# Starting the expert accumulator one tile ahead, with the image load put before the pack load, in an attention and mixture-of-experts block

**Trace summary.** One profiled execution on the slowest core, in us unless ns is written; L12 is line 12 of the kernel. 1 busy time (PEld: TensorE's weight loads), 2 busy tenths in 40 slices (PEclk: granted clock), 3 DMA queues, 4 the chain that ended last, 5 costly groups with the idle time before them and its releaser, 6 DMA issues. The chain is left out here.

```text
span 2562.2 us, 57736 instructions
## 1 busy us (share of the span) xinstructions
PE 2368.3 (92%) x20228; PEld 1451.3 (57%) x20228; DVE 1683.2 (66%) x4966; ACT 1887.6 (74%) x2967; POOL 1423.2 (56%) x1511
## 2 busy tenths in 40 slices
PE   3699999999999999999999975899999999999997
PEld 2334334334334433433433321799999999999897
DVE  4657677767867867876786665555556566665663
ACT  2587887787788788778878853677777777777775
POOL 2434436535535544653553523577777777777775
PEclk9799999999999999999999988899999999999998
DMA  4221222122112122222211332888888888888885
GB/s 80 62 51 39 51 61 51 51 52 61 50 43 60 51 51 63 51 51 50 62 50 31 86 122 101 297 294 298 293 312 323 312 297 313 296 318 312 293 304 198
DMA packets 174131, 380.64 MB, mean 149 GB/s; under 512 B 23220, under 2 KB 140676, under 8 KB 156180
## 3 DMA queue, kind: packets, MB, share of 16 engines
q1 hardware_dynamic: 155876, 349.55, 41.8%
q0 software_dynamic: 12912, 26.99, 2.9%
q10 hardware_dynamic: 5056, 0.42, 0.3%
HBM read 279.41 MB, written 47.48 MB: 128 GB/s over the span
## 5 line engine op out<-in xcount | busy, mean ns | idle before, releaser
L825 ACT ACTIVATE probs<-ps_s 128x1024 f32<-128x1024 f32 x1024 | 1008.0, 1023 | 210.7 <-PE ps_s L718 207.6
L1458 POOL TENSOR_TENSOR h_split<-h_f,h_split 128x256 f16<-128x256 f32 x828 | 561.6, 692 | 222.1 <-ACT h_f L1431 206.1
L1377 PE MATMUL ps_h<-m_xn_t,packs 128*128 128x256 f16 x4140 | 588.2, 273 | 3.3 <-DMA packs<-expert_pack 3.3
L1427 ACT ACTIVATE h_split<-ps_h,packs 128x256 f16<-128x256 f32 x828 | 392.0, 473 | 245.5 <-PE ps_h L1377 245.3
L731 PE MATMUL ps_o<-probs,v_aug 128*32 128x512 f32 x4096 | 547.0, 606 | 1.1 <-DVE o_sb L851 0.7
L1391 PE MATMUL ps_y<-packs,h_split 128*128 128x192 f16 x4968 | 545.3, 246 | 2.7 <-POOL h_split L1458 2.6
L1103 POOL TENSOR_TENSOR inv_norm<-sumsq,minus_half 128x16 f32<-128x16 f32 x128 | 380.5, 2973 | 273.8 <-DVE sumsq L1046 273.5
L1391 PEld LDWEIGHTS ps_y<-packs,h_split 128*128 128x128 f16 x4968 | 434.6, 97 | 23.4 <-POOL h_split L1458 4.8
L1377 PEld LDWEIGHTS ps_h<-m_xn_t,packs 128*128 128x128 f16 x4140 | 389.9, 98 | 34.4 <-issue 3.5
L1431 ACT ACTIVATE h_f<-ps_h,packs 128x256 f32<-128x256 f32 x828 | 386.0, 466 | 0.0
L718 PE MATMUL ps_s<-even 98*128 98x512 f16 x1024 | 299.2, 382 | 13.3 <-ACT probs L825 11.3
(11 more groups left out here) (224 smaller groups left out, 2803.5 us busy)
## 6 DMA issues: line engine op xcount, KB each, us to landing
packs<-expert_pack SPq DMA_DIRECT2D x138, 1635.0 KB, 8.0
even<-heads SPq DMA_DIRECT2D x192, 96.0 KB, 2.4
stacks_odd<-heads SPq DMA_DIRECT2D x192, 96.0 KB, 2.4
tile_rows<-sorted_rows SPq DMA_DIRECT2D x69, 200.0 KB
tokens<-in_x_dram SPq DMA_DIRECT2D x16, 768.0 KB, 5.5
y_in<-y_tokens SPq DMA_DIRECT2D x15, 768.0 KB, 4.4
out_dram<-y_out SPq DMA_DIRECT2D x15, 768.0 KB, 11.8
even<-heads SPq DMA_DIRECT2D x128, 48.0 KB
```

The lines of the kernel that those rows point to most:

```text
L825: act.activation(probs[:, u % PRING, :], ps_s[:, u % 2, :, :].rearrange("p f n -> p (f n)"), ACT.Exp).then_inc(s_probs, 1)
L1377: mm = pe.matmul(ps_h[:, (STEPS * tile + n) % HBUF, 0:TROWS], w1(par, slot, w, k), xn_t[0:rows_k, par, c, :], start=(i == 0), stop=(i == 4))
L1427: act.activation(h_split[:, (STEPS * tile + n) % HSPLIT, 0, :], ps_h[:, (STEPS * tile + n) % HBUF, 0:TROWS], ACT.Gelu, bias=bias1(par, slo ...
L1458: pool.tensor_tensor(h_split[:, (STEPS * tile + n) % HSPLIT, 1, :], h_f32[:, (STEPS * tile + n) % HBUF, :], h_split[:, (STEPS * tile + n) ...
```

**Starting point.**

| quantity | value |
|---|---|
| time, median of 3 runs | 2570.01 us (2563.9 to 2576.87) |
| time of the profiled execution | 2563.9 us |
| its span | 2562.2 us |
| busy over the span: PE, ACT, DVE, POOL | 92%, 74%, 66%, 56% |
| 1900 to 2200 us of the span: PE busy | 296.34 us of 300 |
| the same window: DVE, ACT, POOL busy | 181.93, 223.96, 225.92 us |
| the same window: granted clock, DMA share, rate | 1.00, 0.85, 312 GB/s |
| tiles between 1650 and 2500 us | 63, about 13.5 us each |

**Computes.**

```python
x = x + _L0_conv_ref(_ln_c(x), ...)                  # attention, heads of 24, 1024 tokens an image
t = _to_tokens(x)
# _L0_ffn_ref(_ln_t(t)):
scores = jnp.einsum('bsd,de->bse', x, gate_w) + gate_b
probs = jax.nn.softmax(scores, axis=-1)
topk_vals, topk_idx = jax.lax.top_k(probs, TOP_K)    # 2 of 4
...
masked = masked / (jnp.sum(masked, axis=-1, keepdims=True) + 1e-09)
h = jax.nn.gelu(jnp.einsum('bsd,edh->ebsh', x, w1) + b1[:, None, None, :], approximate=False)
y = jnp.einsum('ebsh,ehd->ebsd', h, w2) + b2[:, None, None, :]
out = jnp.einsum('bse,ebsd->bsd', masked, y)
t = t + out
```

**Modification.** The vector engine begins the accumulator of the next tile at step 9 (the tenth), where it began that of the tile itself at step 6. It waits there for both packs of the next tile; the first such start, for tile 0, lies ahead of the tiles. The add of the first expert (step 10) and the token cast (moved from step 11 to 10) come behind it. The sync engine's rows load waits for the same count of starts, which is now reached one tile earlier. In the sync engine's program the load of a finished image, with its wait for the token stores, now stands ahead of the load of the first pack and its wait.

```diff
 XN_AT, CAST_AT, SUB_AT, N_AT = 2, 3, 5, 7
-ACC_AT, ADD_AT, SCATTER_ROWS_AT = 6, (10, 4), 8
-TOKEN_AT = 11
-TILE_PRE_STEPS, TILE_ACC_STEPS = SLOT + 2, 2 * SLOT - 1
+ACC_AT, ADD_AT, SCATTER_ROWS_AT = 9, (10, 4), 8
+TILE_PRE_STEPS = 3 * SLOT + 1
...
-    def start_acc(dve, tile, par):
-
-        sums = Steps(dve, s_sums, TILE_ACC_STEPS * tile)
+    def start_acc(dve, tile, nxt, pre):
+
         for slot in range(2):
-            dve.wait_ge(s_pack[par][slot], loaded(tile))
+            dve.wait_ge(s_pack[nxt][slot], loaded(tile + 1))
         for slot in range(2):
             for t in range(SLOT):
-                ins = dve.scalar_tensor_tensor(acc[:, par, t, :], bias2(par, slot), rows[:, par, t, GATE + slot:GATE + slot + 1],
-                                               acc[:, par, t, :] if slot else rows[:, par, t, 0:C], ALU.mult, ALU.add)
+                ins = dve.scalar_tensor_tensor(acc[:, nxt, t, :], bias2(nxt, slot), rows[:, nxt, t, GATE + slot:GATE + slot + 1],
+                                               acc[:, nxt, t, :] if slot else rows[:, nxt, t, 0:C], ALU.mult, ALU.add)
                 if slot == 0 or t < SLOT - 1:
-                    sums.mark(ins)
+                    pre.mark(ins)
             if slot == 0:
-                sums.wait(sums.n)
+                pre.wait(pre.n)
         ins.then_inc(s_acc0, 1)
-        dve.wait_ge(s_acc0, tile + 1)
+        dve.wait_ge(s_acc0, tile + 2)
...
-            if n == ACC_AT and main:
-                start_acc(dve, tile, par)
             if n == ADD_AT[0] and main:
                 add_expert(dve, tile, par, 0, own)
...
-            if n == TOKEN_AT:
+            if n == ACC_AT:
+                start_acc(dve, tile, nxt, pre)
+            if n == ACC_AT + 1:
                 if tile + 1 >= TBUF:
                     dve.wait_ge(s_put, 16 * SLOT * (tile + 3 - TBUF))
                 dve.tensor_copy(token[:, (tile + 1) % TBUF, :], rows[:, nxt, :, ID]).then_inc(s_token, 1)
...
                 for slot in range(2):
-                    sp.wait_ge(s_w2, STEPS * i + NK * (slot + 1))
-                    load_pack(sp, i + 2, slot)
                     for b in range(B - 1):
                         if slot == 0 and i == image_done(b) + 1:
                             sp.wait_ge(s_put, 16 * SLOT * (image_done(b) + 2))
                             load_image(sp, b)
+                    sp.wait_ge(s_w2, STEPS * i + NK * (slot + 1))
+                    load_pack(sp, i + 2, slot)
                     for b in range(B - 1):
                         if slot == 0 and i == image_done(b) + GROUPS + 2:
                             sp.wait_ge(s_turned, GROUPS * (b + 1))
```

More of the change, by code:

```diff
@@ L1285, in expert_stage @@
     s_pre = sem("m_pre")
-    s_sums = sem("m_sums")
     s_own = sem("m_own")
```

**Estimate beforehand.** The tensor engine was taken to bound the expert stage. Two thirds to three quarters of 53 to 80 us lost at 15 image loads, less 14 us gained, gave about +35 us: 2605 us, range 2568 to 2650.

**After the run.** New time over old: 1.006, so slower.

The changed kernel takes 2585.42 us, median of 5 runs (2577.99 to 2588.67), against 2568.17 us before (median of 5, 2563.9 to 2576.87): ratio 1.006, 95% interval 1.0034 to 1.0087. It is slower by 17 us, about half of the 35 us that were forecast. The profiled execution took 2582.74 us, its span is 2580.9 us, against 2562.2 before: 18.7 us more. The two executions are still level when the expert stage begins (a first group of second products at 1617.21 and 1617.28 us), so all of it comes from that stage.

What follows compares the result with a forecast made beforehand.

Steps and rivals of the forecast that it cites:

- The bound: Expert stage: the tensor engine sets the pace, busy 296.3 of 300 us at full granted clock, so little can be won.
- The gain term: Tensor engine's waits behind the transposed copies: 13.6 us in 11 cases, so at most 14 us gained.
- Ordinary tiles do not stall: Tiles without an image load: a late pack delays the first-half add a few microseconds, and the tensor engine does not wait.
- The chain at an image load: At 15 image loads: after the packs land come start (2.35 us) and add (0.8 us), and the tensor engine waits.
- holding the first pack back behind the image makes the second pack late: Sync queue at image loads: first pack behind the image, so the packs end near 2030.5 to 2032.5, against 2028.7 before.
- counter-case: Image loads: token stores land almost at once, both packs by 2028, only the 13.6 us of waits go: 2557 us.
- the wait of 3.5 to 5.5 us at each image load: Tensor engine at 15 image loads: 2.5 to 4.5 us plus perhaps 1 us each, some 53 to 80 us in all.
- the landing of the second pack: At one image load: image and two packs end near 2030.5 to 2032.5; the tensor engine wants the add at about 2031.
- the token stores: Stores that the image load waits for: they land at 2015.5 to 2017.5 at the image load considered.
- the transfer of image and two packs: Sync queue at an image load: 4.0 MB at about 300 GB/s, ending near 2030.5 to 2032.5.
- The 1 us for late transposes: At each of 15 image loads: perhaps 1 us more of tensor engine waiting, on top of 2.5 to 4.5 us.
- cut its own sum by a quarter to a third: Image loads: of some 53 to 80 us only two thirds to three quarters taken, as the queue may drain faster.

**Why the prediction was right in its direction and wrong in its size and in its cause.**

**The main cause.** The changed kernel is slower (ratio 1.006) because the vector engine works through its program in order, and the accumulator start that was put a tile ahead waits there for weight packs of which the second has often not landed. What stands behind it, the first expert's add and then the cast and split of the next tile's input, is late, and at each of 15 image loads the tensor engine waits for the add: 24.6 us in all. With the start made not to need the packs (it reads token rows in the place of the second biases, which are left out of the result), and nothing else changed, the kernel took 2549.44 us, 36 us less than the changed kernel's 2585.42 and 0.84% less than the kernel before. The Trainium skill states in "PSUM — Partial Sum Buffer", section "Engine vs sequencer instructions", that "ScalarE/VectorE/GpSimdE queues are strict FIFO". By that rule, the traces agree: with the add ahead of the start the wait did not go but moved, to the transposes of the next tile's input, 23.2 us.

**The bound.** The prediction named it rightly: the tensor engine sets the pace of the expert stage (296.3 of 300 us busy), and the outcome is the sum of its waits.

**The gain term**, at most 14 us of waits behind the transposed copies, was right by the traces. They were 14.5 us before and are 0 in the changed kernel. In the runs without the pack wait they are gone as well, and the profiled spans are 2549.2 us and, with the old order of the queue, 2547.7 us against 2562.2: 13.0 and 14.5 us less. By the medians those two runs gained 21 to 22 us, which is more than the term allows.

**Ordinary tiles do not stall**, said the prediction, as the add is only a few microseconds late there. Right for the changed kernel: the vector engine waited for a pack in 61 of 63 tiles between 1650 and 2500 us, mostly 1.5 to 3 us, and the tensor engine's 15 waits all lie at image loads.

**The chain at an image load** was named rightly: second pack, accumulator start, add, tensor engine. Its length was right too: 3.15 us were put from the landing to the end of the add, and from the begin of the start to the next second product were 3.2 us in the mean of the 15. This step gave the direction.

**The step that failed in cause: that holding the first pack back behind the image makes the second pack late.** The prediction compared one image load: in the kernel before its second pack landed at 2028.7 us, and now it was to land at 2030.5 to 2032.5. With the old order put back (the first pack load ahead of the image load) and the early start kept, the kernel took 2585.86 us, no faster, and waited 28.3 us for the add. The order moved the start hardly at all: it began 1.8 us ahead of the moment at which the tensor engine stopped with the old order, and 1.55 us ahead with the new one (means of the 15 image loads), since the second pack is issued sooner (by 2.3 us at this image load) but has the image and the first pack beside it. With the new order alone, and the start where it was, the kernel took 2558.3 us, ratio 0.9961 (0.9946 to 0.9976): the order is the half of the change that helps by itself. The prediction's own numbers could have shown it: with the old order, 2028.7 + 2.35 + 0.8 is 2031.85 us, already behind the 2031 at which the tensor engine wanted the add. Its counter-case, with both packs there by 2028 and 2557 us in all, fails by the same sum: 2028 + 3.15 is 2031.15 us. At the same image load in the changed kernel, laid over the kernel before by the next tile's first pack load, the start began at 2028.4 us, close to this counter-case, and the tensor engine still waited 1.01 us.

**The step that failed in size: the wait of 3.5 to 5.5 us at each image load, 53 to 80 us in all.** Measured are 1.64 us in the mean, 3.12 us at the longest, 24.6 us in all. The term that was too large is the landing of the second pack: it was put 0.5 us ahead of the tensor engine's need to 1.5 us behind it, and the start began 1.55 us ahead of it in the mean. Most of that is in the token stores, which were to be in at 2015.5 to 2017.5 us at this image load; laid over the kernel before in the same way, the image load went out at 2014.8 us, because no pack load ran beside the stores and they were in 3.9 us sooner than in the kernel before. The rest is in the transfer of image and two packs, put at 15 us from the image load's issue and measured at 14.4 us in the mean. The 1 us for late transposes was 0 in the changed kernel. The prediction had cut its own sum by a quarter to a third with no row behind it; about 49 us of loss were left, twice the 24.6 us of waits.

**A term that was missing: the clock.** The prediction had no term for it. Behind four of the waits, of 2.08 to 3.12 us, the granted clock fell to 0.50 for some 3 to 7 us, which is the 1.2 GHz level: 8.6 us in all by the clock's shortfall, nearly as much as the 10.1 us that the waits themselves added. Four other waits of 2.04 to 2.08 us were not followed by a fall, nor were the seven of 0.91 to 1.06 us. With the add put ahead of the start, both waits of 2.77 us were followed by a fall; with the old order of the queue as well, neither of two such waits was. The Trainium skill names in "TensorE: Matmul & The Clock Gate", section "What's actually happening", two states of this clock, half rate and full rate. By that rule, the trace agrees: of this kernel's stretches of 2 us, those from 1980 to 1984 us read 0.50, and the values between lie at the edges of such a fall. With waits of up to 1.4 us the kernel before had no fall in the stage.

**What stays open**: why a wait of 2.08 us is at times followed by a fall of the clock and at times not; why the new order of the queue gains 0.4% by itself; and how much of the kernel before's own spread from run to run (2556.84 to 2578.26 us) is of this kind. The medians fell by 21 to 22 us without the pack wait, the profiled spans by 13.0 and 14.5 us; the kernel before ran at 2563.9 us when it was profiled, below its median of 2570.9 us in the series of those two runs, and what made that spread is not shown.

**What to carry to other kernels.**

Before an instruction is moved ahead in an engine's program, look at everything that it waits for at its new place, and then at what stands behind it there: an early wait for a buffer that is only needed late delays the whole in-order program, and moving one victim ahead only shows the next. Test a two-part change in its parts: here one half gained 0.4% and the other lost more. If only a small piece of a large transfer is needed early (here biases in a pack of 1635 KB), the wait, and not the four instructions, is the price: without it no wait of the tensor engine here led back to them.

**What the runs showed of the hardware.**

The loads of one queue slowed the stores of another: with a 1635 KB pack load started about 1.4 us ahead of the last token store, the image load that waits for the stores went out 6.3 us behind that store, against 2.35 us without the pack load. In the 14 us behind an image load of the changed kernel (2020 to 2034 us) the 16 DMA engines moved 343 GB/s, and 401 to 423 GB/s in the stretches of 2 us from 2028 to 2036 us, with the next pack load among it; the mean of the kernel before from 1650 to 2500 us is 305 GB/s. In the changed kernel, waits of the tensor engine of 2.04 us or more were followed by a granted clock of 0.50 in four cases of eight. By the clock's shortfall a fall cost about 1.7 us three times and 3.5 us once, beside the wait itself.
